# Head experts: one 0/1 sum and one projection a block in place of sixteen pairs of projections

### What does this kernel compute?

```python
def _L1_ffn_ref(x, Wm, bm, expert_emb, W1, b1, W2, b2, Wo, bo):
    BS, L, D = (4, 256, 128)
    H, E, K = (8, 16, 2)
    HD = D // H                      # 16
    h = x @ Wm + bm
    t = h.reshape(bs * L_ * H, HD)   # every head of every token is a row
    logits = t @ expert_emb
    w = softmax(logits)
    topw, topi = top_k(w, K)
    hmid = gelu(einsum('td,edi->tei', t, W1) + b1)      # I = 64 for each of 16 experts
    eo = einsum('tei,eio->teo', hmid, W2) + b2
    comb = (eo of the two chosen experts * topw).sum(axis=1)
    out = comb.reshape(bs, L_, d)
    return out @ Wo + bo
```

### Which lines change?

Gating leaves the two quads of a pair of heads added and all four pairs of a block in memory (`gated_late` holds pairs 2 and 3). A matmul with a 0/1 matrix `fold` sums the 8 experts of a strip: four matmuls of 512 columns for s = 0 and four for s = 1 leave the block's 128 head values in one bank. VectorE copies it, and four matmuls with the plain `Wo` project it. The halves of down products stand two units apart instead of one, and `gating` is done by half. VectorE makes the block's last addition, which GpSimd made before. The jobs, the choice, the normalization and the split of heads move to other units.

```diff
+    wo = over("ctx_t", "wo", [P, D])
+    fold = over("ctx_t", "fold", [P, 2, 32])
...
-    PREPARE = {2: ("turn", 0), 3: ("project", 0), 6: ("logit", 0), 26: ("turn_gate", 0), 28: ("turn_gate", 1)}
+    PREPARE = {0: ("turn", 0), 2: ("project", 0), 4: ("logit", 0), 28: ("turn_gate", 0), 30: ("turn_gate", 1)}
-    EXP_AT = 6
+    EXP_AT = 7
...
-    CHOOSE_AT = {9: (0, 1, 2), 10: (3,), 13: (4,), 14: (5,), 17: (6, 7, 8), 18: (9,), 21: (10, 11, 12),
-                 22: (13,), 23: (14,), 24: (15,)}
+    CHOOSE_AT = {9: (0, 1, 2), 11: (3, 4), 15: (5, 6, 7), 17: (8, 9), 19: (10, 11), 23: (12, 13), 25: (14, 15)}
...
-    DOWN_AT = timetable((4 * v + 5 + s, (v, s)) for v in range(QUADS) for s in range(2))
-    GATING_AT = timetable((4 * v + 6, v) for v in range(QUADS))
-    OUT_AT = timetable((8 * hp + 15 + (0, 1, 4, 5)[n], (hp, n)) for hp in range(HP) for n in range(4))
-    X_AT = 13
-    HEADS_AT = 4
+    DOWN_AT = timetable((4 * v + 5 + 2 * s, (v, s)) for v in range(QUADS) for s in range(2))
+    GATING_AT = timetable((4 * v + 6 + 2 * s, (v, s)) for v in range(QUADS) for s in range(2))
+    SUM_AT = {6: 0, 8: 1}
+    SUMMED_AT, OUT_AT, X_AT = 8, 9, 11
+    NORMALIZE_AT = 29
+    HEADS_AT = 3
...
         def down(k, v, s):
             if s == 0:
                 pe.wait_ge(s_hid, UNITS * k + 4 * v + 4)
-                wait(pe, s_read, QUADS * k + v)
+            wait(pe, s_read, halves(k, v) + s - 1)
...
-            s, second = divmod(n, 2)
-            for i in (2 * second, 2 * second + 1):
-
-                m = T.matmul(ps_o[:, i, :], gated[:, hp % 2, s, i * P:(i + 1) * P], wo[:, hp * 2 + s, :],
-                             start=(hp == 0 and s == 0 and i == 0), stop=(hp == HP - 1 and s == 1),
-                             skip_group_check=True)
...
+        def sum_experts(k, s):
...
+            for hp in range(HP):
+                m = T.matmul(ps_sum[32 * hp:32 * hp + 32, :], fold[:, s, :], gated_of(hp)[:, s, :],
+                             start=(s == 0), stop=(s == 1))
+            m.then_inc(s_sum, 1)
+
+        def out(k):
+
+            pe.wait_ge(s_summed, k + 1)
+            for i in range(BT):
+                m = T.matmul(ps_o[:, i, :], summed[:, i * P:(i + 1) * P], wo[:], start=True, stop=True)
+            m.then_inc(s_wo, 1)
...
-        def gating(k, parity, v):
+        def gating(k, parity, v, s):
...
-            V.scalar_tensor_tensor(to, ps_e[:], b_down[:, v % EG:v % EG + 1], gate[:, v % GRING],
+            V.scalar_tensor_tensor(to[:, s], ps_e[:, s], b_down[:, v % EG:v % EG + 1], gate[:, v % GRING, s],
                                    ALU.add, ALU.mult).then_inc(s_read, 1)
+            if v == QUADS - 1:
+                dve.wait_ge(s_read, halves(k, v) + s + 1)
+                last = gated_of(HP - 1)[:, s]
+                V.tensor_tensor(last, last, gated1[:, s], ALU.add).then_inc(s_gated, 1)
+
+        def take_sum(k):
+            dve.wait_ge(s_sum, 2 * (k + 1))
+            V.tensor_copy(summed[:], ps_sum).then_inc(s_summed, 1)
```

More of the change, by code:

```diff
@@ L1284, in head_experts @@
     gated1 = over("ctx_t", "gated1", [P, 2, BLOCK])
-    wo = over("ctx_t", "wo", [P, H1, D])
+    summed = over("ctx_t", "summed", [P, BLOCK])
+    wo = over("ctx_t", "wo", [P, D])
+    fold = over("ctx_t", "fold", [P, 2, 32])
     emb = over("ctx_t", "emb", [P, P])
@@ L1288, in head_experts @@
     w_up = over("k_t", "w_up", [P, 2, PAIRS, P])
+    gated_late = nc.alloc_sbuf_tensor_at("D_gated_late", [P, 2, 2, BLOCK], F32, offset=before.home["k_t"])
     xt = over("k_t", "xt", [P, BLOCK])
@@ L1321, in head_experts, with gated_of @@
     ps_o = before.ps_o[:].rearrange("p a (i d) -> p (a i) d", d=D)
+    ps_sum = before.ps_o[:].rearrange("p a q -> p (a q)")
+    def gated_of(hp):
+        return (gated, gated_late)[hp // 2][:, hp % 2]
     s_w_first = sem("s_w_first")
@@ L1339, in head_experts @@
     s_gate = [sem(f"s_gate{i}") for i in range(GRING)]
+    s_sum = sem("s_sum")
+    s_summed = sem("s_summed")
     s_wo = sem("s_wo")
@@ L1344, in head_experts, with halves @@
     s_out = sem("s_out")
-    PREPARE = {2: ("turn", 0), 3: ("project", 0), 6: ("logit", 0), 26: ("turn_gate", 0), 28: ("turn_gate", 1)}
+    PREPARE = {0: ("turn", 0), 2: ("project", 0), 4: ("logit", 0), 28: ("turn_gate", 0), 30: ("turn_gate", 1)}
     NPREP = len(PREPARE)
-    EXP_AT = 6
+    EXP_AT = 7
     HEAD_DMAS = 2 * HP
-    CHOOSE_AT = {9: (0, 1, 2), 10: (3,), 13: (4,), 14: (5,), 17: (6, 7, 8), 18: (9,), 21: (10, 11, 12),
-                 22: (13,), 23: (14,), 24: (15,)}
+    CHOOSE_AT = {9: (0, 1, 2), 11: (3, 4), 15: (5, 6, 7), 17: (8, 9), 19: (10, 11), 23: (12, 13), 25: (14, 15)}
     def timetable(entries):
         return {u % UNITS: (what, u >= UNITS) for u, what in entries}
-    DOWN_AT = timetable((4 * v + 5 + s, (v, s)) for v in range(QUADS) for s in range(2))
-    GATING_AT = timetable((4 * v + 6, v) for v in range(QUADS))
-    OUT_AT = timetable((8 * hp + 15 + (0, 1, 4, 5)[n], (hp, n)) for hp in range(HP) for n in range(4))
-    X_AT = 13
-    HEADS_AT = 4
+    DOWN_AT = timetable((4 * v + 5 + 2 * s, (v, s)) for v in range(QUADS) for s in range(2))
[4 more added lines that the diff above has]
+    HEADS_AT = 3
+    ADDS = HP - 1 + 2
+    def halves(k, v):
+        return 2 * (QUADS * k + v)
     def jobs(last):
@@ L1375, in load @@
             sp.dma_start(to[:], io["L1_ffn_" + name]).then_inc(s_w_first, 16)
-        for to, name in ((b_up, "b_up"), (b_down, "b_down"), (wo, "wo")):
+        for to, name in ((b_up, "b_up"), (b_down, "b_down"), (wo, "wo"), (fold, "fold")):
             sp.dma_start(to[:], io["L1_ffn_" + name]).then_inc(s_w, 16)
@@ L1397, in place_gate @@
             sp.wait_ge(s_job_done, jobs_before(k) - 1 + v // (QUADS // 2))
-        wait(sp, s_read, QUADS * k + v - GRING + 1)
+        wait(sp, s_read, halves(k, v - GRING + 1))
         for s in range(2):
@@ L1428, in move @@
         sp.wait_ge(s_out, 16 * BLOCKS)
-    W_FIRST, W_ALL = 16 * 5, 16 * 6
+    W_FIRST, W_ALL = 16 * 5, 16 * 7
     ORDERED = [PREPARE[u] for u in sorted(PREPARE)]
@@ L1475, in down @@
                              hidden[:, (4 * v + i) % RING, s, :], start=True, stop=True)
[L1476 to L1485, removed]
-                    pe.wait_ge(before.s_fin_read, before.fins)
-            s, second = divmod(n, 2)
-            for i in (2 * second, 2 * second + 1):
-                m = T.matmul(ps_o[:, i, :], gated[:, hp % 2, s, i * P:(i + 1) * P], wo[:, hp * 2 + s, :],
-                             start=(hp == 0 and s == 0 and i == 0), stop=(hp == HP - 1 and s == 1),
-                             skip_group_check=True)
-            if n == 3:
-                m.then_inc(s_wo, 1)
+            m.then_inc(s_down, 1)
+        def sum_experts(k, s):
+            pe.wait_ge(s_gated, ADDS * k + HP + s)
+            if s == 0:
+                wait(pe, s_dve_x, k)
+                if k == 0:
+                    pe.wait_ge(before.s_fin_read, before.fins)
+            for hp in range(HP):
[7 more added lines that the diff above has]
+            m.then_inc(s_wo, 1)
         def experts(k, at_unit):
@@ L1504, in experts @@
                     job(k + 1, jobs_before(k) + n, kind, arg)
[L1505 to L1511, removed]
+                if u in DOWN_AT:
+                    what, of_before = DOWN_AT[u]
+                    if not of_before:
+                        down(k, *what)
+                    elif not first:
+                        down(k - 1, *what)
+                if u in SUM_AT and not first:
+                    sum_experts(k - 1, SUM_AT[u])
+                if u == OUT_AT and not first:
+                    out(k - 1)
                 if first:
@@ L1529, in all_blocks @@
                 down(BLOCKS - 1, QUADS - 1, s)
-            for hp, n in (what for what, of_before in OUT_AT.values() if of_before):
-                out(BLOCKS - 1, hp, n)
+            for s in range(2):
+                sum_experts(BLOCKS - 1, s)
+            out(BLOCKS - 1)
         return OnTensor(prepare, ready, up, all_blocks)
@@ L1542, in gelus @@
                 act.wait_ge(s_up, UNITS * k + u + 1)
-                wait(act, s_down, QUADS * k + u // 4 - 1)
+                wait(act, s_down, halves(k, u // 4 - 1))
                 nc.scalar.activation(hidden[:, u % RING, :, :], ps_u[u % 2][:], ACT.Gelu,
@@ L1555, in add_groups @@
         def add_groups(k, hp):
-            pool.wait_ge(s_read, QUADS * k + EG * (hp + 1))
-            to = gated[:, hp % 2]
+            pool.wait_ge(s_read, halves(k, EG * (hp + 1)))
+            to = gated_of(hp)
             G.tensor_tensor(to, to, gated1[:], ALU.add).then_inc(s_gated, 1)
@@ L1564, in add_bias @@
             G.tensor_tensor(to, to, bo[:].unsqueeze(1).to_broadcast([P, BT, D]), ALU.add).then_inc(s_x4, 1)
-        add_groups(0, 0)
-        add_groups(0, 1)
-        add_groups(0, 2)
+        for hp in range(HP - 1):
+            add_groups(0, hp)
         with pool.Fori(1, BLOCKS) as k:
```

(53 more changed lines are left out.)

### What did one profiled run look like?

One profiled execution on the slowest core, in us unless ns is written; L12 is line 12 of the kernel. 1 busy time (PEld: TensorE's weight loads), 2 busy tenths in 40 slices (PEclk: granted clock), 3 DMA queues, 4 the chain that ended last, 5 costly groups with the idle time before them and its releaser, 6 DMA issues.

```text
span 1567.2 us, 44275 instructions
## 1 busy us (share of the span) xinstructions
PE 1406.1 (90%) x18136; PEld 838.0 (53%) x18136; DVE 1010.0 (64%) x2583; ACT 1271.1 (81%) x1579; POOL 326.2 (21%) x260
## 2 busy tenths in 40 slices
PE   4468989989899999999999999999887999999996
PEld 3357979988545555555554555555442444344443
DVE  7988477676545656656566565666467767677641
ACT  3573435555899999999999999999996878888784
POOL 6401772110500200202002020000001212222222
PEclk9777999999999999999999999999998999999998
DMA  9502122622423534325434244342328787777773
GB/s 321 185 1 85 62 87 70 151 73 71 104 63 81 115 81 96 89 63 117 100 79 102 59 103 100 83 95 47 101 40 120 108 128 107 115 121 120 117 109 51
DMA packets 95212, 153.61 MB, mean 98 GB/s; under 512 B 17696, under 2 KB 59936, under 8 KB 94624
## 3 DMA queue, kind: packets, MB, share of 16 engines
q1 hardware_dynamic: 88864, 136.00, 42.8%
q0 software_dynamic: 6144, 14.76, 3.1%
HBM read 40.31 MB, written 18.35 MB: 37 GB/s over the span
## 4 chain that ended last, share of the span: by engine, by line
PE 42%; ACT 24%; issue 14%; DVE 9%; SPq 1%; DMA 0%; DVEq 0%; POOL 0%; ACTq 0%; POOLq 0%
ACT C_probs L2232 23%; PE C_ps_s L1474 7%; PE C_ps_o L2123 6%; PE C_ps_s L1465 5%; PE C_ps_s L883 4%; PE C_ps_s L870 3%; PE C_ps_s L2108 3%; PE C_ps_o L1490 3%; PE C_ps_s L850 2%; PE C_ps_p L2065 2%; PE C_ps_s L839 2%; DVE D_gated L1668 1%; DVE D_hit L1644 1%; PE C_ps_p L2140 1%; PE C_ps_o L860 1%
## 5 line engine op out<-in xcount | busy, mean ns | idle before, releaser
L2232 ACT ACTIVATE C_probs<-C_ps_s 128x1024 f32<-128x1024 f32 x832 | 767.9, 1096 | 13.2 <-PE C_ps_s L2108 12.2
L2123 PE MATMUL C_ps_o<-C_probs,C_values 128*16 128x256 f32 x6656 | 440.8, 382 | 1.4 <-DVE C_o_t L2400 0.4
L1544 ACT ACTIVATE D_hidden<-C_ps_s,D_b_up 128x1024 f32<-128x1024 f32 x256 | 279.0, 1115 | 68.0 <-PE C_ps_s L1465 67.8
L2108 PE MATMUL C_ps_s<-C_queries,C_keys 32*128 32x256 f32 x3328 | 211.8, 328 | 31.4 <-ACT C_probs L2232 29.9
L2123 PEld LDWEIGHTS C_ps_o<-C_probs,C_values 128*16 128x16 f32 x6656 | 154.3, 96 | 139.8 <-issue 5.3
L2108 PEld LDWEIGHTS C_ps_s<-C_queries,C_keys 32*128 32x128 f32 x3328 | 127.0, 183 | 162.3 <-ACT C_probs L2232 140.7
L2277 POOL TENSOR_TENSOR C_o_t<-C_o_t,C_den_t 128x512 f32<-128x512 f32 x32 | 46.8, 1464 | 674.5 <-DVE C_den_t L2404 674.5
L1465 PE MATMUL C_ps_s<-D_up_in,D_w_up_r 64*128 64x512 f32 x512 | 129.3, 503 | 17.9 <-ACT D_hidden L1544 17.9
L1474 PE MATMUL C_ps_s<-D_hidden,D_w_down 128*32 128x512 f32 x1024 | 142.5, 631 | 1.1 <-ACT D_hidden L1544 0.6
L1668 DVE SCALAR_TENSOR_TENSOR D_gated<-C_ps_s,D_b_down,D_gate 128x1024 f32<-128x1024 f32 x64 | 82.1, 1282 | 85.9 <-PE C_ps_s L1474 85.3
L2404 DVE RECIPROCAL C_den_t<-C_den_t 128x256 f32<-128x256 f32 x64 | 111.2, 1741 | 32.4 <-DVEq L2392 29.0
(11 more groups left out here) (302 smaller groups left out, 2005.5 us busy)
## 6 DMA issues: line engine op xcount, KB each, us to landing
D_gate<-D_gate_t SPq DMA_DIRECT2D x128, 256.0 KB, 6.7
C_keys<-C_k_hi SPq DMA_DIRECT2D x128, 200.1 KB, 4.3
C_ctx_t<-ctx_t_dram SPq DMA_DIRECT2D x16, 800.5 KB, 4.7
C_keys<-C_k_lo SPq DMA_DIRECT2D x64, 200.1 KB, 4.1
B_sorted_rows<-B_zeros SPq DMA_DIRECT2D x2, 2944.0 KB, 14.5
B_unit_in<-B_sorted_rows SPq DMA_DIRECT2D x46, 128.0 KB, 2.5
B_result_rows<-B_unit_out SPq DMA_DIRECT2D x46, 128.0 KB
C_queries<-C_q_hi SPq DMA_DIRECT2D x128, 32.0 KB, 2.2
```

What stands on the lines that cost most here:

```text
L1544: nc.scalar.activation(hidden[:, u % RING, :, :], ps_u[u % 2][:], ACT.Gelu, bias=b_up[:, u % PAIRS:u % PAIRS + 1]).then_inc(s_hid, 1)
L2108: m = T.matmul(ps_s[bank(k, 2 * step + j // 2)][:, j % 2, i, :], keys[rows, parity, g, kt * P:(kt + 1) * P], queries[rows, parity, g, :], ...
L2123: m = T.matmul(ps_o[32 * j:32 * j + 2 * DK, g % 2, :], values[:, parity, kt, g * HG + j, :], probs[:, slot(parity, 2 * step + j // 2), j % ...
L2232: nc.scalar.activation(probs[:, slot(parity, n)], ps_s[bank(k, n)][:], ACT.Exp, scale=SCORE_SCALE1).then_inc(s_exp, 1)
```

### What were the times without the change?

| What | Value |
|---|---|
| time, median of 3 runs | 1567.89 us |
| profiled execution: its own time, its span | 1569.03 us, 1567.2 us |
| mean granted TensorE clock | 0.963 of full speed |
| busy share of the span: PE, DVE, ACT, POOL | 90%, 64%, 81%, 21% |
| gelu of the head experts: first and last start | 1172.5 us, 1546.9 us |

### What was expected?

TensorE was taken to bound the head experts, with ScalarE the floor after the change. From 1567.9 us, 34 in seven blocks, 3 in the first and 2 at the end were subtracted: 1529 us, range 1518 to 1543.

### Did it help?

Faster: a run takes 3.3% less time than it did.

The changed kernel takes 1513.87 us (median of 4 runs, 1512.49 to 1515.96) against 1567.6 us: a ratio of 0.967, 95% interval 0.9656 to 0.9685. The two profiled executions differ by 56.5 us of span; 3.5 us of that lie ahead of the first gelu of the head experts, outside the stage.

A forecast was written before the change was run, and what follows sets the result against it.

The forecast's parts named there:

- TensorE bounds the block before: Head experts: in a block's stretch of 47.0 us TensorE is busy for 45.1, ScalarE for 37.7.
- its work falls by 7.6 us to about 37.5 us: TensorE, each block: 11.2 us of projections go, 2.2 of sums and 1.4 of single projections come.
- ScalarE becomes the floor: Head-expert block: 32 gelus of 1.115 us, two table loads of 1.28 and an exponential of about 0.6 make 38.9 us.
- 2.5 us of waiting a block: Units 28 to 7: TensorE's jobs and first sum beside down products outlast the gelus; 2.5 us allowed a block.
- 0.6 us for a lower clock: Each block: 0.6 us allowed for a lower clock after TensorE's new pauses.
- 34 us in seven blocks: Head experts: a block takes 42.0 us instead of 46.9, 4.9 saved, in seven blocks 34 us.
- 3 us in the first: First block of the head experts, half bound by the attention's leftovers: 3 us saved.
- 2 us at the end: Behind the last gelu: GpSimd's addition and most projections go, the halves overlap, saving 2 us of 19.
- VectorE has room: VectorE, each block: gating by half costs about 1 us more, the new addition and copy 2 us.
- the choice apart from GpSimd's additions gives back what gating by half costs: VectorE: a comparison takes 0.69 us apart from GpSimd's addition, 2.38 beside it; this gives back about the added cost.
- The gate weights could come too late: Strongest opposing case: weights arrive late, every block waits beyond TensorE's saving, about 1575 us; slower was given 0.03.

### Why the time fell by more than was predicted

The main cause: the projections' removal makes TensorE's work 7.6 us shorter in each block of 47 (45.1 to 37.5 us), and in the new order of the units nearly all of that comes through: the block went from 46.65 to 39.87 us. Two kernels with one half of the change each were both slower than before. With the new order around the old projections the kernel took 1582.8 us, 1.1% more; from there the new sums and the single projection took off 69 us. Even against the same kernel with its longest pause filled by useless matmuls (1564.2 us) they took off 50 us. With the new sums and single projection at the old units the kernel took 1587.7 us, 1.3% more than before; but in it VectorE did each unit's gating ahead of its job, as in the changed kernel and not as before, so the exponential waited 1.8 us a block for the logits, a wait that the kernel before doesn't have (0.13 us). With useless matmuls in the pause behind the exponential it took 1576.8 us; less seven times 1.8 us for that wait this gives 1564 us, an estimate, about the time before. So the saved work gave little at the old units, but the exact price of the old order alone was not measured. What the order is worth to the changed kernel is shown more directly by undoing its parts there.

Point by point:

- *TensorE bounds the block before, and its work falls by 7.6 us to about 37.5 us.* Right: it is busy for 37.52 us of a block of 39.90 us.
- *ScalarE becomes the floor: 32 gelus of 1.115 us, two table loads and the exponential, 38.9 us.* This step failed, and its size makes the miss. It took the duration of one recorded gelu for the distance of two. Gelus that follow without a gap start every 1.04 us (22 in 22.86 us), so ScalarE needs 32 x 1.04 + 3.2 = 36.5 us, 2.4 us a block less, and that lies below TensorE's 37.5 us: by its busy time TensorE stays the nearer limit of a block, and ScalarE sets the pace only in the 22 units in which gelus follow without a gap. The trace before had it: three gelus in 3.13 us, and 256 gelus busy for 279.0 us where 256 x 1.115 is 285. "ScalarE: Activation LUTs" of the Trainium skill, in "What ACT_TABLE_LOAD costs", says that activations issued back to back overlap by about 93 ns; the trace has 0.08 us, from (22.86 - 1.11) / 21 = 1.036 us between starts against 1.114.
- *2.5 us of waiting a block and 0.6 us for a lower clock, so 42.0 us.* The allowance was about right in sum (39.9 - 36.5 = 3.4 us against 3.1), by luck, for it was wrong in kind: there was no lower clock in these blocks at all, and the waits took all of it. Together with the floor this gives the miss: 2.4 - 0.3 = 2.1 us a block, 15 us in seven. With the exponential and its table loads left out only 4.7 of 18 us went, and ScalarE's waits for up products grew by 2.4 us a block, so at the block's boundary TensorE's backlog is the limit.
- *34 us in seven blocks, 3 us in the first, 2 us at the end.* From the first gelu's start to the last one's the time fell by 51.2 us where 37 were forecast: a block lost 6.8 us, not 4.9. The end was right: from the last gelu's start 20.3 us became 18.5.
- *VectorE has room, and the choice apart from GpSimd's additions gives back what gating by half costs.* Nearly: gating by half cost 16 x 0.75 - 8 x 1.28 = 1.7 us a block, not 1, and VectorE's busy time rose from 32.6 to 33.3 us. With the choice at its old units the changed kernel was 6.6 us slower, the block 0.9 us longer and VectorE busy for 34.9 us of it.
- *The gate weights could come too late.* They did not. DMA time rose from 78% to 87% of a block, and no wait for them shows in the stage.

What the prediction left out is the order. It counted the timetable as a way to pay smaller costs, and 7.6 us saved as 7.6 us to be had up to the next engine's floor. Undoing only the distance between the two down halves cost 20 us: two units of 1.42 us on TensorE in a row, against a gelu every 1.04 us and two banks between them, leave ScalarE without an up product. Putting back only the first three jobs, the split of heads and the exponential cost 23 us: the logits then stood at the exponential's own unit, and VectorE read them behind a gating. ScalarE waited 1.6 us, TensorE then stood for 2.5 us and in most blocks went on at a lower granted clock, in two at 0.50, that is 1.2 GHz, for 5 us. The kernel before has logits and exponential in one unit too, without such a wait, as VectorE reads the logits there first; so the 23 us are not the price of that place alone, but of it together with the new order of VectorE's work.

The low clock costs by itself. In the kernel before, two blocks kept the full clock behind TensorE's pause of 1.45 us and took 45.7 and 45.8 us, three did not and took 47.2 to 47.3. In the kernel with the new order and the old projections, 2.1 us of useless matmuls in TensorE's pause took 19 us off the time, and in the kernel with the new work at the old units useless matmuls took off 11. In the kernel before they took off only 3 us (ratio 0.998), so the clock is a small part of the 53.7 us. The Trainium skill, in "TensorE: Matmul & The Clock Gate", section "HAM oscillation — how this bites in real kernels", tells of a loop whose every turn waits, cools the clock and pays for the transition again. The trace agrees in part: in the kernel with the new order and the old projections the clock fell to 0.50 for 10 us behind the pause of 2.1 us in four blocks, and stayed at 1.00 behind the same pause in another.

Left open: the kernel with the new work at the old units stayed 0.8% above the kernel before even with its pause at the exponential filled. In 141 us of its trace TensorE waits 18.1 us for gelus and ScalarE 25.4 us for up products, where the changed kernel has 6.6 and 9.8, and TensorE waits 1.8 us a block for VectorE's copy; how these and the exponential's wait share the time was not taken apart. It is open too why the clock falls behind a pause in one block and not behind the same pause in the next.

### What carries over to other kernels?

Work taken from the engine that bounds a loop is a gain only if nothing else makes that engine stand: look at what its neighbours hand it late. Here an engine beside it (VectorE) read one small result behind a step that was itself waiting, and the engine behind it waited 1.6 to 1.8 us a block for that. For the floor of the next engine use the distance between starts in a stretch without gaps, not the mean duration of one. Where two banks lie between producer and consumer, put the heavy steps of the producer in every second turn, not in two neighbouring ones.

### What did the runs show of the hardware?

- A pause of TensorE was followed by the lower clock in some blocks and not in others with the same pause: 1.45 us in four of six blocks (0.65 or 0.66 over the next 4.9 or 5 us) in the kernel before; 1.65 us in one of six (0.66 over 5 us) with the down halves in neighbouring units; 2.1 us in five of six (0.50 over 10 us in four, 0.64 over 4.7 us in one) with the new order and the old projections; 2.5 us in five of six (0.50 to 0.67 over 5 us) with the first jobs and the exponential put back; 3.3 us in all six (0.57 to 0.65 over 4 us) with the new work at the old units. Behind the pauses of 0.5, 0.8 and 0.9 us that were read the clock was 1.00.
- Where it fell, a block took 47.2 us instead of 45.7 in the kernel before, and 51.3 instead of 46.8 with the new order and the old projections.
- Useless matmuls in such a pause made a kernel 1.2% faster (ratio 1.0108 to 0.9986). In the kernel with the new work at the old units they also kept the clock at 1.00 behind another pause of the block, of 1.77 us, in four of six blocks, where without them all six had 0.67 or 0.68.
- ScalarE's activations of 128x1024 overlapped by 0.08 us, so that a busy time of 270.3 us stands against 256 x 1.114 = 285 us.
- A product on VectorE of 128x512 took 0.69 us alone and on average 2.10 us where it fell beside GpSimd's addition, and that addition then took 2.75 us instead of 2.38.
